# Second attention: two fp32r parts, keys in two row groups, score matmuls in pairs, three score banks, and rows copied into the stacks without DRAM

## The edit

- Queries and keys are cut into two fp32r parts, not three bf16 ones; a head's stack has three pairings, 48 rows. ScalarE makes the first part, VectorE the rest; GpSimd's and ScalarE's steps for the second and third part are gone.
- Keys 0 to 511 lie on partitions 0 to 47, keys 512 to 1023 on partitions 64 to 111; the queries lie on both. The two matmuls of a pair use different row groups and different banks.
- The stacks are filled from SBUF, with one copy per 16 rows: 12 per head, and 4 copies for the maxima instead of 2. Nothing goes through DRAM.
- Transposed scores have three banks instead of two, the weighed values one instead of two; turned heads now take turns in the maxima's ring of banks. Values are weighed four tiles behind their scores.
- 4 filling matmuls stand ahead of the first score tile, not 38. GpSimd makes the four normalised rows of `z` that VectorE made.

```diff
-PARTS = 3
-NPOS = 6
+PARTS = 2
+NPOS = 3
 STACK = NPOS * DK
 SHIFT_ROWS = 2
+ROWS = 64
...
-        w2_hi, k_stack = region([("w2_hi", [P, K, HID], F32R)], [("k_stack", [P, SLOTS, S], BF16)])
+        w2_hi, k_stack = region([("w2_hi", [P, K, HID], F32R)], [("k_stack", [P, SLOTS, HALF], F32R)])
         w2_lo, w2_raw, q_stack = region([("w2_lo", [P, K, HID], F32R)], [("w2_raw", [P, K, HID], F32)],
-                                        [("q_stack", [P, SLOTS, HALF], BF16)])
+                                        [("q_stack", [P, SLOTS, HALF], F32R)])
...
-                                      [("k_parts", [P, K * PARTS, S], BF16)], [("moe_part", [P, 2, 2, D], F32)])
+        *qT, k_pair, moe_part = region([(f"qT_{n}", [P, K, S], F32R) for n in ("hi", "lo")],
+                                      [("k_pair", [P, C * K * PARTS, HALF], F32R)], [("moe_part", [P, 2, 2, D], F32)])
...
-        q_dram = nc.dram_tensor("q_rows", [D, NPOS, HALF], BF16).ap()
-        k_dram = nc.dram_tensor("k_rows", [D, NPOS, S], BF16).ap()
...
+        PART_OF = ((0, 0, 1), (0, 1, 0))
+        def unit_pair(n):
             which, m, c, _ = UNITS[n]
-            return (q_parts, k_parts)[which][:, PARTS * m:PARTS * m + PARTS, HALF * c:HALF * c + HALF]
-        ST, PV, LAG = 4, 6, 3
+            first = PARTS * (K * c + m)
+            return (q_pair, k_pair)[which][:, first:first + PARTS, :]
+        ST, ST_BANKS, PV = 4, 3, 7
...
+        def max_bank_turns():
+            yield from (("tile", 0, q) for q in range(TH))
+            yield "maxima", 0
+            yield from (("tile", 1, q) for q in range(TH))
+            for j in range(NH - 2):
+                yield "tile", j + 2, 0
+                yield "maxima", j + 1
+                yield "tile", j + 2, 1
+                yield "tile", j + 2, 2
+                if j > 0:
+                    yield "head", j - 1
+                yield "tile", j + 2, 3
+            yield from (("maxima", NH - 1), ("head", NH - 3), ("head", NH - 2), ("head", NH - 1))
+        STEP = {turn: n + 1 for n, turn in enumerate(max_bank_turns())}
+        LATE_BANK = {STEP["head", NH - 3]: 3, STEP["head", NH - 2]: 0, STEP["head", NH - 1]: 4}
+        def max_bank(step):
+            return LATE_BANK.get(step, 2 * ((step - 1) % 2))
+        def key_tile(s):
+            return s // 2 + TH * (s % 2)
+        def group_rows(g, many):
+            return slice(ROWS * g, ROWS * g + many)
...
-            def store_unit(n):
-                which, m, c, _ = UNITS[n]
-                own = unit_parts(n)
-                sources = ((own, own[:, 0:2, :], own[:, 0:1, :]) if which else
-                           (own[:, 0:1, :].to_broadcast([P, 3, HALF]), own[:, 1:2, :].to_broadcast([P, 2, HALF]),
-                            own[:, 2:3, :]))
-                sp.wait_ge(part3_done, n + 1)
-                for first, many, src in zip((0, 3, 5), (3, 2, 1), sources):
-                    sp.dma_start((q_dram, k_dram)[which][P * m:P * m + P, first:first + many,
-                                                         HALF * c:HALF * c + HALF], src).then_inc(unit_stored[n], 16)
-            def load_stack(stack, rows, sems, j):
-                sp.dma_start(stack[0:STACK, j % SLOTS, :], rows[DK * j:DK * j + DK, :, :]
-                             .rearrange("r a s -> (r a) s")).then_inc(sems[j % SLOTS], 16)
+            def load_rows_of(which, g, j, c):
+                stack, loaded_sems = ((q_stack, q_loaded), (k_stack, k_loaded))[which]
+                m, row = j // (NH // K), DK * (j % (NH // K))
+                first = PARTS * (K * c + m)
+                for n in range(NPOS):
+                    to = ROWS * g + DK * n
+                    sp.dma_start(stack[to:to + DK, j % SLOTS, :].bitcast(F32),
+                                 (q_pair, k_pair)[which][row:row + DK, first + PART_OF[which][n], :].bitcast(F32))\
+                        .then_inc(loaded_sems[j % SLOTS], 16)
+            def load_keys(j, c):
+                load_rows_of(1, c, j, c)
+            def load_queries(j):
+                for g in range(2):
+                    load_rows_of(0, g, j, 0)
             def load_shift(j):
-                sp.wait_ge(max_read, transposed_step(j))
-                for row, src in ((STACK, neg_hi), (STACK + 1, neg_lo)):
-                    sp.dma_start(q_stack[row:row + 1, j % SLOTS, :].rearrange("o (t p) -> o t p", p=P),
-                                 src[:, j % 2, :]).then_inc(shift_loaded[j % SLOTS], 16)
+                sp.wait_ge(max_read, STEP["maxima", j])
+                for n in range(SHIFT_ROWS):
+                    for g in range(2):
+                        row = ROWS * g + STACK + n
+                        sp.dma_start(q_stack[row:row + 1, j % SLOTS, :].bitcast(F32), negated[:, j % 2, n, :].bitcast(F32))\
+                            .then_inc(shift_loaded[j % SLOTS], 16)
...
-            for n in range(EARLY_UNITS):
-                store_unit(n)
-            sp.wait_ge(unit_stored[2], 3 * 16)
-            sp.wait_ge(tile_ready, CUT_A)
+            sp.wait_ge(prepared, 3)
+            sp.wait_ge(rest_done, 1)
             for j in range(SLOTS):
-                load_stack(q_stack, q_dram, q_loaded, j)
-            store_unit(4)
-            for n in (0, 4):
-                sp.wait_ge(unit_stored[n], 3 * 16)
+                load_keys(j, 0)
+            sp.wait_ge(rest_done, 3)
             for j in range(SLOTS):
-                load_stack(k_stack, k_dram, k_loaded, j)
-                if j == 1:
-                    store_unit(5)
-            for n in (1, 3, 5):
-                sp.wait_ge(unit_stored[n], 3 * 16)
+                load_queries(j)
+            sp.wait_ge(rest_done, 5)
+            for j in range(SLOTS):
+                load_keys(j, 1)
+            sp.wait_ge(rest_done, len(UNITS))
             load_shift(0)
...
-                    load_stack(q_stack, q_dram, q_loaded, j + SLOTS)
-                    load_stack(k_stack, k_dram, k_loaded, j + SLOTS)
+                    load_queries(j + SLOTS)
+                    for c in range(C):
+                        load_keys(j + SLOTS, c)
...
-            pool.memset(k_stack[STACK:STACK + SHIFT_ROWS, :, :], 1.0).then_inc(prepared, 1)
-            pool.wait_ge(prepared, 2)
+            for g in range(2):
+                pool.memset(k_stack[ROWS * g + 32:ROWS * g + ROWS, :, :].bitcast(F32), 1.0).then_inc(prepared, 1)
+            pool.wait_ge(prepared, 3)
             pool.memset(vh[:, :, :, :], 1.0).then_inc(prepared, 1)
...
-            def third_part(n):
-                own = unit_parts(n)
-                pool.wait_ge(part2_done, n + 1)
-                pool.tensor_tensor(own[:, 2, :], rest32[:, n % 2, :], own[:, 1, :], ALU.subtract)\
-                    .then_inc(part3_done, 1)
-            for n in range(len(UNITS)):
-                third_part(n)
...
+                if j == 1:
+                    ln_z.wait_roots(pool, PAIRS - 1)
+                    for t in range(TH):
+                        ln_z.normalise(pool, t, z[:, t, :], tok[:, t, :]).then_inc(z_done, 1)
...
-            def first_part(n):
+            def unit_first(n):
                 which, m, c, bank = UNITS[n]
                 act.wait_ge(unit_ready, n + 1)
-                act.activation(unit_parts(n)[:, 0, :], banks[:, bank, :], ACT.Copy,
-                               scale=1.0 if which else DK ** -0.5).then_inc(part1_done, 1)
-            def second_part(n):
-                act.wait_ge(rest_done, n + 1)
-                act.activation(unit_parts(n)[:, 1, :], rest32[:, n % 2, :], ACT.Copy).then_inc(part2_done, 1)
+                act.activation(unit_pair(n)[:, 0, :], banks[:, bank, :], ACT.Copy,
+                               scale=1.0 if which else DK ** -0.5).then_inc(unit_hi, 1)
...
-            def exponential(j, kt):
-                n = T * j + kt
+            def exponential(j, s):
+                n = T * j + s
                 act.wait_ge(st_ready, n + 1)
                 if j >= 2:
-                    act.wait_ge(pv_done, 4 * (j - 2) + kt // 2 + 1)
-                act.activation(probs[:, n % (2 * T), :], banks[:, ST + n % 2, :], ACT.Exp).then_inc(exp_done, 1)
+                    act.wait_ge(pv_done, 4 * (j - 2) + s // 2 + 1)
+                act.activation(probs[:, n % (2 * T), :], banks[:, ST + n % ST_BANKS, :], ACT.Exp).then_inc(exp_done, 1)
...
-                dve.wait_ge(part1_done, n + 1)
-                if n >= 2:
-                    dve.wait_ge(part3_done, n - 1)
-                dve.scalar_tensor_tensor(out=rest32[:, n % 2, :], in0=banks[:, bank, :],
-                                         scalar=1.0 if which else DK ** -0.5, in1=unit_parts(n)[:, 0, :],
+                dve.wait_ge(unit_hi, n + 1)
+                own = unit_pair(n)
+                dve.scalar_tensor_tensor(out=own[:, 1, :], in0=banks[:, bank, :],
+                                         scalar=1.0 if which else DK ** -0.5, in1=own[:, 0, :].bitcast(F32),
...
```

(216 more changed lines are left out.)

44 lines of the change are left out of this document (15 added, 29 removed).

## The computation

```python
x = x + _layernorm(attn_mlp(_layernorm(x)))     # 4 x 1024 x 256, one head of 256, then an MLP of 256, 1024, 256
x = x + _layernorm(ffn(_layernorm(x)))          # the part below
...
xn = layer_norm(x, g1, b1)
q = (xn @ Wq).reshape(B, S, 16, 16).transpose(0, 2, 1, 3)
k = (xn @ Wk).reshape(B, S, 16, 16).transpose(0, 2, 1, 3)
v = (xn @ Wv).reshape(B, S, 16, 16).transpose(0, 2, 1, 3)
scores = jnp.einsum('bhqd,bhkd->bhqk', q, k) / np.sqrt(16)
attn = jax.nn.softmax(scores, axis=-1)
o = jnp.einsum('bhqk,bhkd->bhqd', attn, v)
o = o.transpose(0, 2, 1, 3).reshape(B, S, D) @ Wo
x = x + o
...                                             # layer norm, 8 experts, the best two of each token
```

## Where the time went without the edit

| | before |
|---|---|
| time, median of 3 runs (lowest to highest) | 332.22 us (332.03 to 349.88) |
| the profiled execution's own time | 332.05 us |
| its span, slowest core | 330.3 us |
| spans of the 8 cores | 327.6 to 330.3 us |
| TensorE busy | 308.8 us (94%) |
| VectorE busy | 215.2 us (65%) |
| ScalarE busy | 185.9 us (56%) |
| GpSimd busy | 68.6 us (21%) |

### Profiler output for the unedited kernel

One profiled execution on the slowest core, in us unless ns is written; L12 is line 12 of the kernel. 1 busy time (PEld: TensorE's weight loads), 2 busy tenths in 40 slices (PEclk: granted clock), 3 DMA queues, 4 the chain that ended last, 5 costly groups with the idle time before them and its releaser, 6 DMA issues.

```text
span 330.3 us, 6313 instructions; the slowest of 8 cores (327.6 to 330.3 us)
## 1 busy us (share of the span) xinstructions
PE 308.8 (94%) x2502; PEld 223.2 (68%) x2502; DVE 215.2 (65%) x425; ACT 185.9 (56%) x341; POOL 68.6 (21%) x72
## 2 busy tenths in 40 slices
PE   8979799999999999998999999999999999999980
PEld 4868778989989988977854444444444446578970
DVE  4674835245255784883279888888888873567576
ACT  1537869279468077046204777777677777333440
POOL 2131200910950134143300000000000000010462
PEclk9998979999999999999999999999999999899996
DMA  6930054000001000029740121112111100000001
GB/s 164 261 119 1 13 212 127 2 0 0 2 0 34 0 0 3 1 87 300 210 121 2 39 71 54 39 39 58 52 39 38 38 3 0 2 2 0 0 3 64
DMA packets 15584, 18.16 MB, mean 55 GB/s; under 512 B 1857, under 2 KB 12993, under 8 KB 15554
## 3 DMA queue, kind: packets, MB, share of 16 engines
q1 hardware_dynamic: 15552, 17.75, 18.4%
q10 hardware_dynamic: 2, 0.00, 0.0%
HBM read 12.47 MB, written 5.24 MB: 54 GB/s over the span
## 4 chain that ended last, share of the span: by engine, by line
PE 79%; DVE 11%; ACT 4%; issue 3%; POOL 2%; POOLq 0%; ACTq 0%
PE banks L105 13%; PE banks L106 13%; PE banks L107 13%; PE banks L1324 11%; PE banks L1296 9%; PE banks L1313 8%; PE banks L1230 4%; PE banks L1179 2%; DVE maxima L884 2%; ACT f L519 2%; DVE x_in L99 1%; PE banks L1333 1%; POOL vh L488 1%; PE banks L1185 1%; PE banks L1078 1%
## 5 line engine op out<-in xcount | busy, mean ns | idle before, releaser
L652 ACT ACTIVATE probs<-banks 128x512 f32<-128x512 f32 x128 | 76.0, 598 | 46.3 <-PE banks L1313 42.3
L884 DVE TENSOR_REDUCE maxima<-banks 128x1 f32<-128x1024 f32 x64 | 77.9, 1223 | 21.7 <-PE banks L1296 19.8
L1313 PE MATMUL banks<-q_stack,k_stack 98*128 98x512 bf16 x128 | 48.5, 384 | 0.4 <-ACT probs L652 0.4
L1324 PE MATMUL banks<-probs,vh 128*32 128x128 f32 x1024 | 41.2, 279 | 0.0
L1324 PEld LDWEIGHTS banks<-probs,vh 128*32 128x32 f32 x1024 | 24.1, 109 | 24.7 <-issue 14.3
L1296 PE MATMUL banks<-k_stack,q_stack 96*128 96x512 bf16 x128 | 38.4, 381 | 1.9 <-DVE maxima L884 0.7
L707 DVE TENSOR_TENSOR wide_lo<-f,wide_hi 128x512 fp32r<-128x512 f32 x32 | 24.1, 760 | 22.5 <-ACT wide_hi L512 22.5
L1230 PE MATMUL banks<-wqk_hi 128*128 128x512 f32 x95 | 27.5, 430 | 0.0
L488 POOL COPY vh<-rows_v 128x128 f32<-128x128 f32 x16 | 4.6, 293 | 107.1 <-PE banks L1324 107.1
L519 ACT ACTIVATE f<-banks,columns 128x512 f32<-128x512 f32 x20 | 14.0, 698 | 19.5 <-PE banks L107 15.2
L1313 PEld LDWEIGHTS banks<-q_stack,k_stack 98*128 98x128 bf16 x128 | 13.1, 103 | 17.1 <-issue 8.8
(11 more groups left out here) (215 smaller groups left out, 687.0 us busy)
## 6 DMA issues: line engine op xcount, KB each, us to landing
k_stack<-k_rows SPq DMA_DIRECT2D x16, 192.0 KB, 2.6
k_rows<-k_parts SPq DMA_DIRECT2D x4, 384.0 KB, 3.6
q_stack<-q_rows SPq DMA_DIRECT2D x16, 96.0 KB, 1.9
x_in<-in_x SPq DMA_DIRECT2D x4, 256.0 KB, 5.1
w_raw<-in_W2T SPq DMA_DIRECT2D x1, 1024.0 KB, 9.4
w_raw<-in_W3T SPq DMA_DIRECT2D x1, 1024.0 KB, 12.0
xT_raw<-in_U SPq DMA_DIRECT2D x1, 1024.0 KB, 8.0
qk<-in_U SPq DMA_DIRECT2D x1, 1024.0 KB, 6.6
```

The costliest lines, as they stand in the source:

```text
L652: act.activation(probs[:, n % (2 * T), :], banks[:, ST + n % 2, :], ACT.Exp).then_inc(exp_done, 1)
L884: dve.tensor_reduce(maxima[:, j % 2, q:q + 1], banks[:, 2 * ((step - 1) % 2):2 * ((step - 1) % 2) + 2, :], AX.XY, ALU.max).then_inc(max_re ...
L1313: pe.matmul(banks[:, ST + n % 2, :], k_stack[0:rows, slot, P * kt:P * kt + P], q_stack[0:rows, slot, :], start=True, stop=True).then_inc(s ...
L1324: mm = pe.matmul(banks[VW * u:VW * u + VW, PV + j % 2, 0:QUARTER], vh[:, j % 2, kt, :], probs[:, (T * j + kt) % (2 * T), QUARTER * u:QUART ...
```

## Timing with the edit

New time over old: 1.1889, so slower.

The changed kernel takes 394.88 us (median of 4 runs, 393.32 to 396.89) where the kernel before takes 332.26 us. The ratio is 1.1889, with a 95% interval of 1.1868 to 1.1911: slower by 62.6 us. The forecast was 320 us, within 312 to 334.

The account below looks back on a forecast made before the run. TensorE set the pace of the second attention before; after the change VectorE's maxima would, at about 6.2 us a head. 332.2 - 7 (heads) - 5 (start) = 320 us, range 312 to 334.

Parts of the forecast that it names:

- The cost of a copy: SyncE's queue in the second attention: 0.31 us to issue a copy, so 6.1 us of issuing a head, just under the pace.
- strongest rival: SyncE's queue: at 0.6 us a copy, 9.6 us a head, 35 us lost, end near 370 us; slower by over 2%: 0.16.
- The start: Ahead of the second attention: 39 small copies issued by 159 to 160 us, first maxima near 161 not 166 us, 5 us saved.
- The pairs: Second attention's score matmuls: two on different row groups run side by side, taking 1.7 us off a head's 3.5 us.
- The pace of a head: Second attention: TensorE needs about 4.9 us, VectorE's maxima become the limit, about 6.2 us a head instead of 6.72.
- the heads give: Second attention: some 14 heads, each 0.5 us shorter, save 7 us.

## Review

### Why the prediction was wrong

The main cause is SyncE's queue. The change fills a head's stack with 12 copies of 16 rows and writes the maxima's rows with 4 more, all out of one queue, where two loads and two copies did before. Each takes 0.57 to 0.63 us to issue and 0.04 us to the next, so the queue needs 10.1 us a head, and a head takes 10.1 us or more where it took 6.72. With 4 copies a head instead of 12 (as many bytes, but other rows, so that scores are of other dimensions) the kernel took 336.1 us instead of 394.9. And the kernel before, with nothing changed but the two loads a head cut into 12 copies for heads 4 to 15, took 348.3 us instead of 332.2; one of its cores kept the upper clock in all heads and still ended 9 us later than the slowest core did before.

The Trainium skill, page "DMA: Bandwidth & Descriptors", section "Issuing engines are not separate DMA queues", calls the time to initiate a DMA "usually small relative to the DMA itself". Here the trace shows 0.59 us against 1.9 us from issue to landing; small for one, but 16 in a row are 10.1 us, while the DMA engines stay busy for 0.11 to 0.20 of the time between 180 and 320 us.

Point by point:

- **The cost of a copy: the step that failed.** The forecast took 0.3 us for a copy of 16 rows, because a stack load of 96 rows takes 0.31 us to issue, and so found 6.1 us of issuing a head, just under the pace of 6.2. Measured were 0.59 us, and 10.1 us a head. The size of the copy doesn't set it: out of SBUF, 16 rows and 48 rows both cost 0.57 to 0.59 us, and in the kernel before with its loads cut in pieces, 16 rows from DRAM cost 0.42 us, as much as the 96 rows of the keys and more than those of the queries. The row that told it stood in the same trace: the shift, a copy from SBUF to SBUF of 1 KB, took 0.6 us. The forecast named 0.6 us a copy as its strongest rival and gave 370 us for it (332 + 35 = 367).
- **The start.** First maxima were forecast at 161 us instead of 166, with 39 copies of 0.3 us issued from 147.5 us on. The queue began earlier, at 139.1 us, but the 39 copies took 25.7 us, 0.66 us each with steps and waits, and the maxima came at 166.2 us: the same step failed. TensorE idled 10.9 us ahead of them, since the 38 filling matmuls had been cut to 4, and its clock fell to 0.50.
- **The clock: left out of the forecast.** Once the queue holds TensorE up in every head, the granted clock stays at 0.50 in most of the second attention (0.970 to 0.981 over the kernel before, 0.774 to 0.810 after). At half clock TensorE needs 9.9 us a head, nearly what the queue needs, so the two hide behind each other. With all copies kept and filling matmuls put in the waits, the clock was back at 1.00 in most of the stage, the queue still needed 9.94 us a head, and the kernel still took 1.149 times as long as before. By that run the queue is worth at most 0.149 x 332.3 = 50 us of the 62.6, as the fills take 3.44 us of each head themselves, and the clock at least 13 (an estimate). These 13 us show at the two ends of the stage, where the queue doesn't hide them: from the first maxima to the first transposed scores are 16.7 us without the fills and 11.4 with them, and from the start of head 13 to the last scores 25.9 and 18.4. The Trainium skill, page "TensorE: Matmul & The Clock Gate", section "Why this matters for your kernels", asks to avoid long idle gaps between bursts of matmuls, as the clock goes back to its lower level behind one. The traces agree on the order: each fall in the heads, on every core of every profiled run, came in or behind a wait of 1.1 us or more. But 1.1 us is a short gap, it was enough on some cores and not on others, and here the measurement decides. With 4 copies a head and fills in the waits no such wait was left, and no core fell.
- **The pairs: they overlap, but a pair saves less than a whole matmul.** The forecast let two score matmuls in different row groups cost what one did, 0.22 us. At the upper clock the next instruction starts 0.32 to 0.44 us after a pair (one core, 190 to 245 us), where two singles took 0.43 us. The pace of a head came out as forecast all the same: with 4 copies a head, undisturbed heads take 6.2 us, limited by VectorE's maxima (7.56 busy of 8 us), and at half clock, where TensorE is the limit, a head takes 9.94 us, which is 4.97 at the upper clock if all of it scales (an estimate; the forecast had 4.9). With the loads of the output projection moved out of the way too, cores that kept their clock ended at 314.9 to 318.0 us, against 327.6 to 330.3 before. On the fastest of them the heads give 8.1 us (7 forecast) and the earlier start 8.8 (5 forecast). The gain is real, and in the changed kernel the queue and the clock take it back.
- **What the relief of the queue is worth by itself** was less than expected: 336 us, not 315 to 325. A wait of one or two microseconds was enough for some cores to lose the clock for 10 to 48 us, and the kernel ends with its slowest core. With fills in the waits all eight cores of one execution ended at 320.9 to 323.4 us.

What stays open: why a copy out of SBUF costs 0.59 us whatever its rows; why, of cores with the same wait, some lose the clock and others don't; whether the paired matmuls on 48 and 50 rows make a fall last longer; and whether real rows can be brought in with four copies a head, as the runs with four copies moved other rows. That copies issued from a second engine's queue would help was not tried.

### What to carry to other kernels

Count the DMAs per round of a loop, multiply by the issuing time of the nearest row of the same kind (SBUF to SBUF here, not DRAM to SBUF), and compare with the loop's period, before looking at bytes: here 16 x 0.63 us met a round of 6.2 us. A change that makes TensorE faster than its neighbours leaves it idle between bursts; check the granted clock by stretch and by core, because here a single wait of 1.1 us was followed by 48 us at half clock on three cores of eight. When two limits sit at the same height (10.1 us of queue, 9.9 us at half clock), taking away the one that follows from the other shows little: giving back the clock alone brought 9 us (386.1 instead of 394.9), relieving the queue brought 59. And filling matmuls are work too: 14 of them took 3.44 us of each head, so a run with them shows less of what it was to separate than it seems.

### What the runs showed of the hardware that wasn't expected

- Issuing on SyncE doesn't go by size: 0.42 us for 16 rows from DRAM, 0.31 us for the 96 rows of the queries (96 KB), 0.42 us for the 96 rows of the keys (192 KB); out of SBUF 0.57 to 0.59 us for 16 rows (32 KB) and for 48 rows (96 KB).
- The half clock can hold with TensorE always busy: with four copies a head, one core was at 0.50 from 200 to 240 us, busy 10.00 of each 10 us, and then rose to 1.00 with no change in its work.
- The fall isn't the same on every core: of two cores with the same work and 1.1 us of idle time each at the same step, one stayed at 1.00 and one went to 0.50, and their spans are 314.9 and 334.0 us.
- How long the clock stays down differs with the kernel: 3 to 7 us in the kernel before with its loads cut up (one matmul on 96 or 98 rows at a time), 3 to 48 us, mostly 10 or more, in the runs with four copies a head (pairs on 48 and 50 rows). Nothing was run that separates the matmuls' form from the rest.
